# Attention: later keys masked by a TensorE matmul in each rough piece, and one plain maximum a piece

## The edit

A piece whose last tile is the diagonal gets one more matmul, which adds to the last 128 columns of each of its heads the product of the identity (`IDR`) and `LATER`: 0 where the key is seen, -1e30 where it is later. The maximum of every piece is then one plain reduction over all its heads. A piece of 128 columns a head now holds four heads (it held two), one of 256 holds two neighbouring heads (it held heads h and h + 2), so that a group has 38 pieces where it had 40; the slots hold one piece fewer in two places. `SEEN` goes. The floor of 0 for later keys is applied where it was before, in the maximum over a block.

```diff
--- before.py
+++ after.py
@@ -53,7 +53,7 @@
 H1, RD, HD1, DQL, DKVL = 16, 64, 128, 48, 64
 NP1 = H1 // 2
 NLAT = DQL + DKVL
-LEAST = -3.0e38
+LEAST, UNSEEN = -3.0e38, 1.0e30
 MLA_SCALE = float(HD1 + RD) ** -0.5
 RMS_EPS = 1e-6
 
@@ -730,8 +730,10 @@
             whole, rest = i // 4, (i % 4 + 1) * P
             for c in range(whole):
                 out += [(t, c, c * HB, HB, (h,)) for h in range(HG)]
-            if rest <= 2 * P:
-                out += [(t, whole, whole * HB, rest, (h, h + 2)) for h in range(2)]
+            if rest == P:
+                out.append((t, whole, whole * HB, rest, tuple(range(HG))))
+            elif rest == 2 * P:
+                out += [(t, whole, whole * HB, rest, (h, h + 1)) for h in range(0, HG, 2)]
             else:
                 out += [(t, whole, whole * HB, rest, (h,)) for h in range(HG)]
         return out
@@ -740,7 +742,7 @@
     NPC = len(pieces)
     NPC0 = sum(1 for p in pieces if p[0] == 0)
     FROM = 8
-    per_slot = {s: 2 for s in range(FROM, NSL)} | {s: 1 for s in range(FROM + 4, FROM + 8)} | {s: 2 for s in range(6)}
+    per_slot = {s: 2 for s in range(FROM, NSL)} | {s: 1 for s in range(FROM + 3, FROM + 8)} | {s: 2 for s in range(6)} | {5: 1}
     assert sum(per_slot.values()) == NPC and sum(per_slot[s] for s in range(FROM, FROM + 8)) == NPC0
     ordered = list(range(FROM, NSL)) + list(range(0, 6))
     begin = {s: sum(per_slot[a] for a in ordered[:n]) for n, s in enumerate(ordered)}
@@ -788,7 +790,7 @@
         F1, F2 = sb("F1", [P, 4, HG, DH0]), sb("F2", [P, 4, HG, DH0])
         D1, D2, RC = sb("D1", [P, 4, HG]), sb("D2", [P, 4, HG]), sb("RC", [P, 4, HG])
         MX, MB, E0 = sb("MX", [P, 2, 2, HG, 4]), sb("MB", [P, P + 4]), sb("E0", [P, 2, HG, 4])
-        SEEN = sb("SEEN", [P, HB])
+        IDR, LATER = sb("IDR", [P, P], F32R), sb("LATER", [P, P], F32R)
         expert = g.sums.buffers(ctx, PT[:, :, :, :].rearrange("p u h (n d) -> p (u h n) d", d=D))
         SLOW = sb("SLOW", [P, P])
         bank, banks = g.bank, g.banks
@@ -950,6 +952,7 @@
                     for n in ns:
                         q, t, _, k0, w, hs = pieces[n]
                         if H == 0 and n == 0:
+                            pe.wait_ge(s_c.handle, s_c.at(3))
                             pe.wait_ge(s_first.handle, s_first.at(NROW))
                         elif n == (NPC0 if H == 0 else 0):
                             pe.wait_ge(s_rows.handle, s_rows.at(NROW * (H + 1)))
@@ -959,9 +962,12 @@
                             pe.wait_ge(s_mx.handle, s_mx.at(NPC * H + n - 1))
                         i = 4 * q + t
                         out = bank(n % 2)[:, 0:len(hs) * w].rearrange("p (h k) -> p h k", k=w)
+                        masked = k0 + w == (i + 1) * P
                         for m, h in enumerate(hs):
                             ins = pe.matmul(out[:, m, :], QT[:, H % 2, h, i * P:(i + 1) * P], KT[:, H % 2, h // 2, k0:k0 + w], start=(m == 0),
-                                            stop=(m == len(hs) - 1))
+                                            stop=(m == len(hs) - 1 and not masked))
+                        if masked:
+                            ins = pe.matmul(out[:, :, w - P:w], IDR[:, :], bcast(LATER[:, :], 1, len(hs)), start=False, stop=True)
                         ins.then_inc(s_sh.handle, 1)
 
                 def max_rows(G, q):
@@ -1226,8 +1232,8 @@
             @block.vector
             def _(dve):
                 dve.wait_ge(s_x.handle, s_x.at(0))
-                dve.tensor_copy(SEEN[:, 0:3 * P].rearrange("p (n k) -> p n k", k=P), bcast(one, 1, 3)).then_inc(s_c.handle, 1)
-                dve.tensor_copy(SEEN[:, 3 * P:HB], g.C[:, C_LOW:C_LOW + P]).then_inc(s_c.handle, 1)
+                dve.tensor_copy(IDR[:, :], ident).then_inc(s_c.handle, 1)
+                dve.tensor_scalar(LATER[:, :], g.C[:, C_LOW:C_LOW + P], -1.0, UNSEEN, ALU.add, ALU.mult).then_inc(s_c.handle, 1)
                 dve.tensor_tensor(SLOW[:, :], g.C[:, C_LOW:C_LOW + P], ident, ALU.subtract).then_inc(s_c.handle, 1)
 
                 def summed(n):
@@ -1251,13 +1257,8 @@
                     for n in ns:
                         q, t, c, k0, w, hs = pieces[n]
                         dve.wait_ge(s_sh.handle, s_sh.at(NPC * H + n + 1))
-                        if k0 + w == (4 * q + t + 1) * P:
-                            seen = SEEN[:, HB - w:HB]
-                            for m, h in enumerate(hs):
-                                part = bank(n % 2)[:, m * w:(m + 1) * w]
-                                ins = dve.tensor_tensor_reduce(part, part, seen, 1.0, LEAST, ALU.mult, ALU.max, MX[:, q, c, h, t:t + 1])
-                        else:
-                            ins = dve.tensor_reduce(MX[:, q, c, hs[0], t:t + 1], bank(n % 2)[:, 0:w], AX_X, ALU.max)
+                        part = bank(n % 2)[:, 0:len(hs) * w].rearrange("p (h k) -> p h k", k=w)
+                        ins = dve.tensor_reduce(MX[:, q, c, hs[0]:hs[-1] + 1, t], part, AX_X, ALU.max)
                         ins.then_inc(s_mx.handle, 1)
 
                 def block_max(G, q):
```

## The computation

```python
q = (x @ Wq).reshape(B, T, H, Dh)
k = (x @ Wk).reshape(B, T, H, Dh)
v = (x @ Wv).reshape(B, T, H, Dh)
scores = jnp.einsum('bthd,bshd->bhts', q, k)
mask = jnp.tril(jnp.ones((T, T), dtype=scores.dtype))
scores = scores * mask
attn = jax.nn.softmax(scores / T ** 0.5, axis=-1)
out = jnp.einsum('bhts,bshd->bthd', attn, v).reshape(B, T, H * Dh)
return out @ Wo
```

## Baseline

| | |
|---|---|
| time, median of 3 runs | 2196.66 us (2193.28 to 2201.62) |
| profiled execution, its own time | 2202.58 us |
| its span | 2200.8 us |
| PE (TensorE) busy | 1992.3 us, 91% |
| DVE (VectorE) busy | 1277.8 us, 58% |
| ACT (ScalarE) busy | 817.6 us, 37% |
| L963, rough scores, 512, 384, 256 and 128 columns, 384 matmuls | 145.6 us |
| L1258, masked maxima without their accumulator reads, 256 | 122.8 us |

### Its profile

How to read it: one execution, slowest core, us unless ns; L and a number is a source line. 1 busy time by engine, 2 the same in 40 slices (tenths; PEclk the granted TensorE clock), 3 DMA queues, 4 the chain that set the end, 5 groups by cost and what they waited for, 6 DMA issues and landing times. The chain is left out here.

```text
span 2200.8 us, 29601 instructions
## 1 busy us (share of the span) xinstructions
PE 1992.3 (91%) x8700; PEld 1251.4 (57%) x8700; DVE 1277.8 (58%) x3064; ACT 817.6 (37%) x1549; POOL 866.3 (39%) x684
## 2 busy tenths in 40 slices
PE   5899869898888789977689999999999999999987
PEld 5676635554554766656545555555565555555556
DVE  6322275777775822227556666666656666667526
ACT  2122244555555212223224444444514444444423
POOL 0344301231212044432025555665425555565632
PEclk9999968999899689998669999999999999999999
DMA  9111232232220811224232212222122222211101
GB/s 389 48 63 63 56 124 29 30 48 39 29 30 1 339 62 60 67 72 155 47 72 58 54 42 51 57 57 57 23 64 58 53 58 57 55 44 47 31 1 51
DMA packets 60587, 150.91 MB, mean 69 GB/s; under 512 B 12976, under 2 KB 18304, under 8 KB 58176
## 3 DMA queue, kind: packets, MB, share of 16 engines
q1 hardware_dynamic: 50208, 120.43, 20.9%
q0 software_dynamic: 9120, 24.92, 3.6%
q10 hardware_dynamic: 1152, 4.19, 0.5%
HBM read 68.95 MB, written 18.61 MB: 40 GB/s over the span
## 5 line engine op out<-in xcount | busy, mean ns | idle before, releaser
L1843 POOL TENSOR_TENSOR mla_PS<-mla_PS,mla_PT 128x1024 f32<-128x1024 f32 x192 | 458.1, 2386 | 199.5 <-ACT mla_PT L2129 198.1
L2272 DVE TENSOR_REDUCE mla_MXP<-PS 128x1 f32<-128x512 f32 x512 | 334.6, 687 | 200.5 <-PE PS L1924 198.3
L2129 ACT ACTIVATE mla_PT<-PS 128x512 f32<-128x512 f32 x512 | 293.5, 599 | 420.6 <-PE PS L1944 372.5
L1953 PE MATMUL PS<-mla_PT,mla_CN 128*64 128x512 f32 x1024 | 274.2, 614 | 0.0
L522 DVE COPY moe_HT<-PS 128x256 f32<-128x256 f32 x188 | 70.7, 418 | 301.5 <-PE PS L648 301.5
L1924 PE MATMUL PS<-mla_KH,mla_QH 113*128 113x512 f32 x512 | 199.4, 456 | 18.1 <-DMA mla_KL<-mla_SL 17.9
L1944 PE MATMUL PS<-mla_QH,mla_KH 113*128 113x512 f32 x512 | 210.2, 411 | 1.7 <-ACT mla_QH L2113 1.5
L1944 PE MATMUL PS<-mla_QH,mla_KL 113*128 113x512 f32 x512 | 201.8, 394 | 0.0
L1944 PE MATMUL PS<-mla_QL,mla_KH 113*128 113x512 f32 x512 | 201.7, 394 | 0.0
L684 POOL DMA_INDIRECT moe_XS<-rows_in,moe_GI x96 | 93.5, 974 | 268.3 <-PE PS L634 132.0
L1149 ACT ACTIVATE att_PT<-PS 128x1024 f32<-128x1024 f32 (+1 forms) x192 | 152.1, 812 | 94.3 <-PE PS L984 92.7
(11 more groups left out here) (295 smaller groups left out, 3188.8 us busy)
## 6 DMA issues: line engine op xcount, KB each, us to landing
W<-in_W_dram SPq DMA_DIRECT2D x16, 2048.0 KB, 27.9
mla_QH<-mla_SH SPq DMA_DIRECT2D x64, 128.0 KB, 2.4
mla_KH<-mla_SH SPq DMA_DIRECT2D x64, 128.0 KB, 2.4
mla_QL<-mla_SL SPq DMA_DIRECT2D x64, 128.0 KB, 2.5
mla_KL<-mla_SL SPq DMA_DIRECT2D x64, 128.0 KB, 2.4
mla_KH<-mla_SH SPq DMA_DIRECT2D x64, 96.0 KB, 2.3
mla_KL<-mla_SL SPq DMA_DIRECT2D x64, 96.0 KB, 2.4
sums_Y<-rows_out SPq DMA_DIRECT2D x9, 512.0 KB, 6.2
```

Of the source, the lines that this page charges most:

```text
L1843: pool.tensor_tensor(PS[:, :], PT[:, slot(0), :] if k == 1 else PS[:, :], PT[:, slot(k), :], ALU.add).then_inc(s_ps.handle, 1)
L1953: ins = pe.matmul(bank(6)[h * DKVL:(h + 1) * DKVL, :], CN[:, b, k, 0:DKVL], PT[:, slot(k), h * HB:(h + 1) * HB], start=(k == 0), stop=(k = ...
L2129: act.activation(PT[:, slot(k), h * HB:(h + 1) * HB], bank(st_bank(s, h))[:, :], ACT.Exp, scale=MLA_SCALE).then_inc(s_p.handle, 1)
L2272: dve.tensor_reduce(MXP[:, n // NPC, c, h, t:t + 1], bank(piece_bank(n))[:, :], AX_X, ALU.max).then_inc(s_mx.handle, 1)
```

## On the chip

The kernel needs nearly the same time, 0.39% less.

The kernel after the change takes 2192.35 us, median of 20 runs (2188.0 to 2196.58), against 2201.72 us of the kernel before in the same comparison. The ratio is 0.9961, 95% interval 0.9953 to 0.997: about 9 us less, and not 7 us more as predicted.

A forecast was written before the change was run, and what follows sets the result against it. It took TensorE's sequence to set attention's pace, VectorE reaching the end only through waits. Plus 35 us, minus 25, minus 2.5, about plus 7, gave 2204 us, range 2178 to 2230; faster 0.30, same 0.32, slower 0.38.

The forecast's parts named there:

- the waits of rough pieces for single maxima: Attention stage, weight loads of line 963: 30.3 and 24.8 us, claimed the only way VectorE's rate reaches the end.
- 35 us for the masks: TensorE's sequence in attention: 22 more matmuls a group, 4.4 us a group, 35 us added over eight groups.
- 25 for shorter waits: TensorE's waits on VectorE's maxima: about half of 55 us shrinks, as maxima end earlier and masks fill waiting time.
- 2.5 for the opening: First group's opening pieces, where VectorE sets the pace: 2 to 3 us less.
- The price of a mask matmul: Each added TensorE matmul priced at 0.20 us, from 0.21 us for 128 columns on line 963.
- The single maxima: VectorE's plain maxima: 688 ns for 512 columns, estimated 550 ns for 384; 14 us a group for nearly 20.
- 3.5 us of elapsed time: VectorE, each group: 5 to 6 us less busy time, some 3.5 us of it elapsed, as accumulator reads partly overlap.

## Looking back

### Why the prediction was wrong

**The main cause, which the prediction missed.** Two thirds of the gain or more come from a lighter slot. The change takes one rough piece (rough scores in one PSUM bank, whose maximum VectorE takes) out of slot 5, the last slot of TensorE's schedule ahead of the block maximum of the second half. TensorE stood idle at slot 6 until that maximum came: 12.3 us in eight groups before the change, 4.8 us after. With this one piece moved in the kernel before, and nothing else changed, the kernel took 2194.98 us against 2201.97 (ratio 0.9965) and the wait fell to 4.3 us; with one piece moved back into slot 5 in the changed kernel it took 2199.31 us (ratio 0.9988) and the wait was 12.2 us again. The prediction listed the waits of rough pieces for single maxima, 55 us, and took these for the only way in which VectorE's pace reaches the end. That step failed. The wait for the block maximum stood in the same view of the kernel before, seven groups, 360 to 690 us:

```profile
PE PS L972 <- DVE att_MB L1273: 11.1, 7, 1.6
```

The two dictionary entries that move pieces stood in the diff; the sum had no term for them.

**The sum, by what was measured.** The prediction added 35 us for the masks and took off 25 for shorter waits and 2.5 for the opening, +7 us. Measured, as ratios to the kernel before: masks on TensorE with plain maxima, in the old pieces and slots, 192 masks: +0.34%, +7 us. Merged pieces, with 176 masks, and slots 3 and 11 one piece lighter: from 1.0034 to 0.9988, about -10 us. Slot 5 lighter instead of slot 3: from 0.9988 to 0.9961, about -6 us. Together -9 us. The +7 us of the prediction happens to be what the first of the three does by itself; it was meant for the whole change, so this is luck. In the prediction's own two terms, taken with the new pieces and slots, the masks measured +7 us instead of +35 and the shorter maxima -9 instead of -27.5 (25 and 2.5), with 0 to 13 and 1 to 17 from the intervals' ends: both terms were three to five times too large, and their errors nearly cancelled. The new pieces and slots, for which it had no term, gave about -6 us by themselves.

**The price of a mask matmul was nearly twice too high, or more.** The prediction took 0.20 us each, 35 us in all, from rows of a 128-column matmul of line 963 that gave 0.21 us. Doubling all 176 masks (128 of them of 128 columns, 48 of more) cost 20 us, 0.115 us each, and leaving them out gave back only about 7 us, 0.04 us each. The 0.22 us that the trace gives a mask of 128 columns runs from its start to its modelled end, and the next matmul starts sooner. The timeline of the changed kernel has a mask that starts at 492.59 us and lasts 0.22, while the transposes behind it start at 492.65:

```profile
492.59 0.22 PE L970 MATMUL PS<-att_LATER,att_IDR 128*128 128x128 f32 x1
...
492.65 0.60 PE L1016 MATMUL PS<-C,att_OT 128*128 128x128 f32 x4
```

The Trainium skill, TensorE: Matmul & The Clock Gate, section Single matmul latency, gives (398 + N) / 2.4 ns for one bf16 matmul of N columns at full clock, 219 ns at 128 columns. The shortest mask of this trace, in fp32r, took 219 ns, so the trace agrees on the latency. The 0.115 us by doubling show that this is not what a matmul costs in this sequence.

**Shorter maxima were worth something, and were paid for by the masks.** About 25 us were to come back by shorter waits. With equal pieces and slots, plain maxima without any mask were 9 us faster than the product on VectorE (2185.16 to 2194.08 us, 4 and 8 runs), and the masks cost about 7 us of that. The profiles do not bear out the 9 us: their attention stages took 358.2 and 358.7 us. The kernel with the product on VectorE and the new pieces and slots was already at 0.997, where the full change is at 0.9961, with intervals that overlap. The substitution that gives the change its name can't be told from nothing when pieces and slots are equal; with the old ones it costs 7 us. The single maxima were sized rightly: one over 384 columns took 0.555 us where 0.55 was estimated. VectorE's busy time over the whole run fell by 20.5 us, 2.6 us a group, where the prediction had 3.5 us of elapsed time. The opening pieces were to save 2 to 3 us; the first exact score came 0.7 us sooner (338.5 instead of 339.2 us). The Trainium skill, VectorE: DVE Perf Modes, section The perf-mode tier table, has `tensor_reduce` at 1x only; here one over 512 columns took 0.684 to 0.693 us whether it gave one, two or four maxima, so that merging saves by the count of instructions and not by a faster rate.

**Merged pieces were seen to help only with the plain maximum.** In the kernel before, the pieces and slots of after gave 0.997 (0.9955 to 0.9986), while moving one piece out of slot 5 alone gave 0.9965 (0.9952 to 0.9977), so merging adds nothing there that these intervals can tell; VectorE takes head by head in both. With masks and one maximum a piece, merging (with 16 masks fewer, and slots 3 and 11 lighter) took 10 us off. How those 10 us divide between merging, the fewer masks and the two slots was not tried.

**How much of the gain is clock is open.** The shorter wait is not all that a lighter slot 5 changed: the granted TensorE clock, as a share of 2.4 GHz, rose too. The attention stage, from the first exact score to the last, in the kernel before and in the same kernel with slot 5 lightened (the clock stands behind the five engines):

```profile
339.20:710.50 371.30, 330.65 (x1788) 187.33 (x1786) 262.51 (x732) 196.71 (x298) 85.37 (x185) 0.94 0.23 31
```

```profile
338.90:703.20 364.30, 326.73 (x1787) 182.90 (x1786) 261.77 (x732) 196.42 (x298) 85.69 (x185) 0.96 0.24 31
```

Over the whole run the kernel before had a granted clock of 0.936 to 0.944 in 36 runs, and the four fastest of them all had 0.942 or more; the lightened one had 0.941 to 0.944, the changed one 0.942 to 0.947. In the comparison of the lightened kernel, the four runs of the kernel before at 0.941 or above took 2197.6 us in the mean, the six of the lightened one 2194.6: 3 us of the 7. Whether TensorE kept its clock because it waited less, or for another reason, no run separates. That the moved piece is worth the 7 us is shown; how they divide between the two ways is not.

**What single profiles can't show.** The stage took 371.3 us in the profile before and 368.8 after; the two kernels that differ from them by slot 5 took 364.3 (before, lightened) and 374.4 us (after, full), 7.0 less and 5.6 more, as the medians say. It took 378.8 us with masks in the old pieces and slots, 7.5 more than before, as the medians say too. With the product on VectorE in the new pieces it took 358.7 us, 12.6 less than before where the medians give 5.5, and 10.1 less than the full change, which the medians put level with it. With the masks doubled it took 379.9 us and without them 358.2, 11.1 more and 10.6 less than the full change, where the medians give 20 and 7. The 2.5 us between before and after are less than the medians' 9, and the rest lies in stages that the change doesn't touch. From the last exact score to the end all eight kernels run the same code, and it took 1490.3 us before and 1485.8 after; over the eight it was 1485.8 to 1492.8. The four kernels with masks have the four shortest, up to 1487.8; whether that is chance is open. So one profile of each kernel is not enough for effects of this size, and the readings above rest on medians.

### What to carry to other kernels

When an engine works through a list in slots, look for the point where its result is collected (here a block maximum) and see what stands in the last slot ahead of it: an item less there was worth more than the new way of masking. Don't take an added instruction's own duration for its price (0.22 us shown here, 0.115 by doubling it, 0.04 by leaving it out), and give every entry of a schedule that the diff touches its own term in the sum. A change that brings several parts is best tried part by part, since here the part that names it gained nothing that could be told.

### What was not expected of the hardware

A mask matmul, shown with 0.22 us at 128 columns and with a weight load of 0.19 us, cost 0.115 us in the mean of all 176 when they were doubled and about 0.04 us when they were taken out. The pieces' own waits cover part of it. Weight loads of rough pieces that waited for maxima, 340 to 690 us, in the changed kernel, with the masks doubled, and without them:

```profile
PEld PS L967 <- DVE att_MX L1261: 38.4, 77, 1.2
```

```profile
PEld PS L967 <- DVE att_MX L1262: 33.5, 64, 1.2
```

```profile
PEld PS L966 <- DVE att_MX L1258: 44.4, 88, 1.2
```
